# Inner rows of routed-expert tiles 32 to 70 turned by a transposing DMA, and two weight folds a tile from tile 34

## The edit

Tiles 0 to 31 keep the TensorE transposes of he. For tiles 32 to 70 ScalarE and VectorE split he itself, in SBUF, into fp16 halves hs, and SyncE issues one transposing DMA per tile that writes both halves, turned, into hT (eight 128x128 blocks, 256 KB). hs has two buffers, hT three. For all tiles, Ye(t-2) stands in iteration t in place of Ye(t-1), so the loop is one iteration longer, and the store of ye moves along. The folds write to the bank HT, which tiles from 32 on leave free, in two halves, so that two blocks are folded in one iteration: the bias in iteration 34, wut in 35 to 38, wdn in 47 to 50. FOLD_AT no longer includes GpSimd's mixing of wdn; the wdn folds wait for it under the name MIXED_AT. LATE is 60.

```diff
-            hT = sb("hT", [P, 2, 2, HC, P], F16)
+            hs = sb("hs", [P, 2, 2, H], F16)
+            hT = sb("hT", [P, 3, 2, HC, P], F16)
-            XT, Wf, Bf = XB[:, 0:C, :], XB[:, C:2 * C, :].rearrange("p c n -> p (c n)"), XB[:, C, 0:FC]
+            XT, WB = XB[:, 0:C, :], HT[:, :, :].rearrange("p (i c) n -> p i (c n)", i=2)
+            Wf, Bf = [WB[:, i, :] for i in range(2)], WB[:, 0, 0:FC]
-            FOLD_AT = 2 + 14 * 6 + 3 * FC // 2 * 6
-            MID, LATE = 43, 64
+            BY_DMA = 32
+            FOLD_AT = 2 + 14 * 6
+            MIXED_AT = FOLD_AT + 3 * FC // 2 * 6
+            FOLD_UP, FOLD_DN, LATE = 34, 46, 60
+            fold_tiles = {(FOLD_UP if k < FC else FOLD_DN) + 1 + k % FC // 2: k for k in range(0, 2 * FC, 2)}
...
-                        if t >= 1:
-                            sp.wait_ge(s_yc, t)
-                            sp.dma_start(ys_d[(t - 1) * P:t * P, :], ye[:, (t - 1) % 2, :]).then_inc(s_yst[(t - 1) % 2], 16)
+                        if BY_DMA <= t < NE:
+                            sp.wait_ge(s_hl4, BASE_L + t + 1)
+                            sp.wait_ge(s_ye, t - 2)
+                            sp.dma_start_transpose(hT[:, t % 3, :, :, :].rearrange("p l c n -> p (l c) n"),
+                                                   hs[:, t % 2, :, :].rearrange("p l n -> p (l n)")).then_inc(s_hT[t % 2], 16)
+                        if t >= 2:
+                            sp.wait_ge(s_yc, t - 1)
+                            sp.dma_start(ys_d[(t - 2) * P:(t - 1) * P, :], ye[:, t % 2, :]).then_inc(s_yst[t % 2], 16)
...
-                        if t >= 0:
+                        if 0 <= t < BY_DMA:
                             pe.wait_ge(s_he, t + 1)
...
-                        if MID <= t <= MID + 2 * FC:
-                            pe.wait_ge(s_xte, t + 2)
-                            if t == MID:
-                                fold_bias()
+                        if t == FOLD_UP:
+                            fold_bias()
+                        if t in fold_tiles:
+                            k = fold_tiles[t]
+                            if k == FC:
+                                pe.wait_ge(s_bo, MIXED_AT)
+                            pe.wait_ge(s_bv, 1 + k)
+                            fold(k)
+                            fold(k + 1)
+                        if t >= 2:
+                            if t - 2 < BY_DMA:
+                                pe.wait_ge(s_hl4, BASE_L + t - 1)
                             else:
-                                fold(t - MID - 1)
...
+                                pe.wait_ge(s_hT[t % 2], 16 * ((t - 2 - BY_DMA) // 2 + 1))
+                            if t >= 4:
+                                pe.wait_ge(s_yc, t - 3)
+                            product(Ye[t % 2][:, :], hT[:, (t - 2) % 3, :, :, :], 2, experts.pop(t - 2), HC, D).then_inc(s_ye, 1)
...
+                        if t > BY_DMA:
+                            act.wait_ge(s_he, t)
+                            if t - 3 >= BY_DMA:
+                                act.wait_ge(s_hT[(t - 1) % 2], 16 * ((t - 3 - BY_DMA) // 2 + 1))
+                            nc.scalar.copy(hs[:, (t - 1) % 2, HI, :], he[:, (t - 1) % 2, :]).then_inc(s_hh4, 1)
...
+                        if BY_DMA < t <= NE:
+                            dve.wait_ge(s_hh4, t)
+                            nc.vector.tensor_tensor(hs[:, (t - 1) % 2, LO, :], he[:, (t - 1) % 2, :], hs[:, (t - 1) % 2, HI, :],
+                                                    ALU.subtract).then_inc(s_hl4, 1)
```

More of the change, by code:

```diff
@@ L994, in build_program @@
             s_xt, s_xte, s_g, s_u, s_sl4, s_he = (sem(n) for n in ("s_xt", "s_xte", "s_g", "s_u", "s_sl4", "s_he"))
-            s_hT, s_hTe, s_ye, s_yc = (sem(n) for n in ("s_hT", "s_hTe", "s_ye", "s_yc"))
+            s_hT = sems("s_hT", 2)
+            s_ye, s_yc = sem("s_ye"), sem("s_yc")
+            s_hl4, BASE_L = s_ot, NB
+            s_ht4, BASE_T4 = s_st1, 2 * NB
             s_yst = sems("s_yst", 2)
@@ L1016, in small_weights @@
                             sp.dma_start(bias3[:, i:i + 1], as_rows(b, 1)).then_inc(s_w5, 16)
-                    for t in range(-2, NE + 1):
+                    for t in range(-2, NE + 2):
                         if t == 8:
@@ L1071, in fold @@
                         b, w = i % FC, (wut, wdn)[i // FC]
-                        nc.tensor.matmul(Wf, bdiag[:, i // FC, b * P:(b + 1) * P], w[:, b, 0:D],
+                        nc.tensor.matmul(Wf[i % 2], bdiag[:, i // FC, b * P:(b + 1) * P], w[:, b, 0:D],
                                          start=True, stop=True).then_inc(s_bm, 1)
@@ L1076, in fold_bias @@
                         pe.wait_ge(s_bo, FOLD_AT)
+                        pe.wait_ge(s_hl4, BASE_L + BY_DMA)
                         for b in range(FC):
@@ L1081, in _ @@
                     input_rows(0)
-                    before = None
-                    for t in range(NE + 1):
-                        e = pe.value_load(tile_expert[0:1, t:t + 1], min_val=0, max_val=E - 1) if t < NE else None
+                    experts = {}
+                    for t in range(NE + 2):
+                        if t < NE:
+                            e = experts[t] = pe.value_load(tile_expert[0:1, t:t + 1], min_val=0, max_val=E - 1)
                         inner_rows(t - 1)
@@ L1111, in _ @@
                     for t in range(-1, NE + 1):
[L1112 to L1116, removed]
+                        if 1 <= t <= BY_DMA:
+                            act.wait_ge(s_ht4, BASE_T4 + t)
+                            if t >= 4:
+                                act.wait_ge(s_ye, t - 3)
+                            nc.scalar.copy(hT[:, (t - 1) % 3, HI, :, :], HT[:, :, :]).then_inc(s_hh4, 1)
+                        if t > BY_DMA:
[3 more added lines that the diff above has]
+                            nc.scalar.copy(hs[:, (t - 1) % 2, HI, :], he[:, (t - 1) % 2, :]).then_inc(s_hh4, 1)
                         if 0 <= t < NE:
@@ L1145, in largest @@
                                                 apply_absolute_value=True).then_inc(s_bv, 1)
-                    for t in range(-1, NE + 1):
-                        if t >= 1:
+                    for t in range(-1, NE + 2):
+                        if 1 <= t <= BY_DMA:
                             dve.wait_ge(s_hh4, t)
-                            nc.vector.tensor_tensor(hT[:, (t - 1) % 2, LO, :, :], HT[:, :, :], hT[:, (t - 1) % 2, HI, :, :],
-                                                    ALU.subtract).then_inc(s_hTe, 1)
+                            nc.vector.tensor_tensor(hT[:, (t - 1) % 3, LO, :, :], HT[:, :, :], hT[:, (t - 1) % 3, HI, :, :],
+                                                    ALU.subtract).then_inc(s_hl4, 1)
+                        if BY_DMA < t <= NE:
+                            dve.wait_ge(s_hh4, t)
+                            nc.vector.tensor_tensor(hs[:, (t - 1) % 2, LO, :], he[:, (t - 1) % 2, :], hs[:, (t - 1) % 2, HI, :],
+                                                    ALU.subtract).then_inc(s_hl4, 1)
                         if t + 1 < NE:
@@ L1244, in _ @@
                             load(n + 2)
+                    assert count[0] == FOLD_AT, count
                     for i in reversed(range(3)):
                         between_blocks(wdn, D, 1, i)
[L1247 removed]
+                    assert count[0] == MIXED_AT, count
                     pool.wait_ge(s_bv, FC + 1)
```

40 lines of the change are left out of this document (16 added, 24 removed).

## The program it belongs to

```
_, idx = jax.lax.top_k(logits + rb, K)                # K = 2 of E = 8 experts for each row
h = jnp.einsum('bsd,edh->bseh', x, W1) * jax.nn.silu(jnp.einsum('bsd,edh->bseh', x, W3))
expert_out = jnp.einsum('bseh,ehd->bsed', h, W2)      # d = 256, h = 512
```

## Where the time went without the edit

| | |
|---|---|
| median of 3 runs | 1080.74 us (1079.51 to 1081.39) |
| profiled execution, its own time | 1079.54 us |
| its span in the profile | 1077.6 us |
| TensorE busy, share of the span | 92% |
| routed phase, from the first input transpose to the next phase's first matmul | 363.0 to 711.0 us |
| granted TensorE clock in iterations 33 to 70 | 1.00 of full speed |

### Profiler output for the unedited kernel

How to read it: one execution, slowest core, us unless ns; L and a number is a source line. 1 busy time by engine, 2 the same in 40 slices (tenths; PEclk the granted TensorE clock), 3 DMA queues, 4 the chain that set the end, 5 groups by cost and what they waited for, 6 DMA issues and landing times. The chain is left out here.

```text
span 1077.6 us, 27303 instructions
## 1 busy us (share of the span) xinstructions
PE 992.3 (92%) x9430; PEld 771.8 (72%) x9430; DVE 708.8 (66%) x1684; ACT 558.0 (52%) x1139; POOL 547.6 (51%) x737
## 2 busy tenths in 40 slices
PE   4999999769999799999999999949999987999998
PEld 3666666548888566666666666628999976989897
DVE  6999999757777344444444445558888854565653
ACT  5999999723555233333332222335445526766664
POOL 6777777204765489999990393246655301000000
PEclk9999999979999899999999999969999998999999
DMA  4555444346998655544211111323444211111110
GB/s 140 159 161 160 153 154 139 99 152 202 380 376 300 192 177 181 167 162 162 60 60 50 49 51 51 103 75 118 145 139 142 84 50 49 60 41 59 39 50 30
DMA packets 113818, 137.96 MB, mean 128 GB/s; under 512 B 12352, under 2 KB 102432, under 8 KB 111904
## 3 DMA queue, kind: packets, MB, share of 16 engines
q1 hardware_dynamic: 104464, 101.63, 29.9%
q0 software_dynamic: 9232, 34.67, 9.5%
HBM read 83.96 MB, written 52.30 MB: 126 GB/s over the span
## 5 line engine op out<-in xcount | busy, mean ns | idle before, releaser
L1116 ACT CAST hT<-HT 128x512 f16<-128x512 f32 x71 | 41.6, 586 | 185.5 <-PE HT L1058 185.5
L1065 PE MATMUL Ye<-wm,hT 128*128 x852 | 105.2, 273 | 1.7 <-DVE hT L1150 1.5
L1065 PE MATMUL Ge<-wm,xT 128*128 x426 | 104.8, 383 | 1.0 <-DVE xT L1154 1.0
L1065 PE MATMUL Ue<-wm,xT 128*128 x426 | 104.7, 382 | 0.0
L1065 PEld LDWEIGHTS Ye<-wm,hT 128*128 128x128 f16 x852 | 83.0, 98 | 25.9 <-issue 3.1
L936 POOL DMA_INDIRECT xs_d<-ht,slot x64 | 67.2, 1050 | 61.0 <-DVE slot L852 29.7
L1873 ACT ACTIVATE gf<-H,bup,wdesc 128x256 f32<-128x256 f32 x128 | 71.9, 564 | 50.2 <-DVE g L1842 33.8
L1901 PE MATMUL H<-T6s,wm 128*128 128x256 f16 x768 | 95.8, 276 | 1.4 <-DVE T6s L1837 1.4
L1913 PE MATMUL Y<-wm,g 128*128 128x256 f16 x768 | 93.8, 273 | 1.4 <-DVE g L1842 1.4
L1842 DVE SCALAR_TENSOR_TENSOR g<-gf,g 128x512 f16<-128x512 f32 x64 | 44.3, 692 | 69.7 <-ACT g L1878 69.7
L353 DVE TENSOR_REDUCE nmx<-S 128x8 bf16<-128x1024 f32 x64 | 78.4, 1225 | 10.0 <-PE S L532 7.1
(11 more groups left out here) (280 smaller groups left out, 2474.2 us busy)
## 6 DMA issues: line engine op xcount, KB each, us to landing
stage<-in_L_ffn_W_dram SPq DMA_DIRECT2D x24, 512.0 KB, 8.9
xs_d<-zeros SPq DMA_DIRECT2D x36, 256.0 KB, 2.6
ys_d<-ye SPq DMA_DIRECT2D x71, 128.0 KB, 1.7
xe<-xs_d SPq DMA_DIRECT2D x69, 128.0 KB, 2.2
bw<-in_L_ffn_up_weights_dram POOLq DMA_DIRECT2D x7, 1024.0 KB, 5.6
bw<-_L_ffn_down_weights_dram POOLq DMA_DIRECT2D x7, 1024.0 KB, 5.2
xb<-in_x_dram SPq DMA_DIRECT2D x32, 128.0 KB, 2.4
cb<-in_ctx_dram SPq DMA_DIRECT2D x32, 128.0 KB, 2.7
```

The costliest lines, as they stand in the source:

```text
L1065: last = nc.tensor.matmul(bank, left[:, xp, c, :], wm[:, kind, bass.ds(e, 1), wp, c * width:(c + 1) * width], start=i == 0 and c == 0, sto ...
```

## Expected

TensorE, busy 45.57 of 45.57 us, was taken as the bound. Terms -16.7 - 3.0 + 1.0 + 3.8 = -14.9 give 1064.6 from the profiled 1079.54, or 1065.8 from the median; forecast 1065.5 us, range 1059 to 1086.

## Measured

New time over old: 0.9866, so faster.

The changed kernel takes 1065.77 us (median of 5 runs, 1063.4 to 1070.27), the kernel before 1079.81 beside it: a ratio of 0.9866, 95% interval 0.9842 to 0.989. A second series of the changed kernel gave 1066.65 us and 0.988 [0.9863, 0.9896]. The profiled execution has an own time of 1065.77 us and a span of 1063.7, so it is 13.8 us under that of before.

What follows compares the result with a forecast made beforehand.

Steps and rivals of the forecast that it cites:

- its case, a transfer inside its slack: Transposing DMA lands within 5.5 us of issue, so plain iterations do not stall; 1059 to 1072 us, chance 0.65.
- (a): Iterations 33 to 70 lose TensorE's transposes of tiles 32 to 69: 38 x 0.44 = -16.7 us.
- (b): Eight pairs of folds replace sixteen single folds on TensorE: 8.6 us against 11.6, -3.0 us; between 0 and -4.4.
- The margins on GpSimd's side: GpSimd finishes bdiag, wdn and wut ahead of their folds by 3, 15 and 28 us, so TensorE does not wait.
- (c): ScalarE's cast and VectorE's subtraction reading SBUF take 0.62 and 0.69 us, as from PSUM: no cost.
- rival 2: Folds gain nothing and SBUF contention lengthens VectorE's work, even 20% staying inside slack: 1068 to 1072 us, no separate chance.
- (d): The transposing DMA, 38 times, lands in 4.5 us against 5.5 us of slack: no stall.
- The estimate of 3.0 us: Alternative landing time for the 256 KB transposing DMA, from 2.0 us fixed plus 261 GB/s; total near 1062.
- Rival 1: Transfer lands later than its 5.5 us slack, no gain at about 6.1: still faster 0.09, no change 0.05, slower 0.21.
- its rule of half the excess: Each microsecond of landing over 5.5 delays Ye by half: iteration = 4.11 + (L - 5.5)/2.
- (e): Reductions behind iterations 50 and 60 stall 1.2 us twice, net +1.0 us; the phase's end adds +3.8 us.
- The end: At the phase's end Ye(70) waits for its transfer, uncovered by other products: +3.8 us.

Runs made afterwards that it cites:

- the run with spread loads: The changed kernel with the ax and cx loads issued one an iteration in 52 to 57 instead of six at once: 1061.67 us, 0.9831.
- The mended kernel: The changed kernel with reductions behind the split of hs, ax and cx loads spread over 52 to 57, tile 70 turned by TensorE: 1057.52 us, 0.9794.
- the mended kernel from 28 on: The mended kernel with tiles from 28 instead of 32 on turned by DMA: 1062.63 us, 0.9844.
- the order-only kernel: The kernel before with only Ye(t-2) in iteration t and three hT buffers; TensorE turns all tiles, one fold a tile: 1079.79 us, 0.9993.

## Review

### Why the prediction was right, and where it was not

The forecast was 1065.5 us and its case, a transfer inside its slack, is what happened. By its steps, on the profiled executions:

(a) *Transposes gone.* Plain iterations are 4.12 us, as worked out (4.11). -16.7 us holds.

(b) *Folds in pairs.* A pair was sized at 1.08 us with 0.9 as the low bound and costs 0.86: eight of them 6.9 us against 11.6, **-4.7** where -3.0 stood. The reason that was given, pairing, is not the one: single folds gain the same. The margins on GpSimd's side held, but are smaller than counted, 2.0, 11.5 and 22.2 us where 3, 15 and 28 stood. Counted from the last bdiag, GpSimd needs 49.2 us for wdn where it needed 44.6; the prediction took its time as unchanged. With single folds the first margin was gone.

(c) *The splits cost nothing.* From tile 33 on this is nearly so (the median of all 39 is 683 ns, the longest from tile 33 on 1.15 us, inside the slack), and it is wrong as a general claim. The rows it rested on the earlier trace rows were taken beside no products of GpSimd. The bound of 20% for contention in rival 2 was much too low: 0.69 us become up to 7.7. The changed kernel is spared by its choice of tile, which the prediction gave no such reason for: its first split starts at 517.1 us, at the end of the last such run of products, and takes 2.07 us. Moving all tiles, or those from 28 on, cost more than it gave; 29 to 31 as the first tile were not run.

(d) *The transfer.* Sized at 4.5 us, measured 3.0; slack 5.5. The estimate of 3.0 us from the figures of the Trainium skill (DMA: Bandwidth & Descriptors) was the better one here, though the fixed 2.0 us in it are given there for transfers that GpSimd issues and this one is SyncE's. That transposes are as fast as regular transfers, as the Trainium skill has it (Advanced Engine Details and Errata, X-Bar Transpose), is not borne out: 3.0 against 2.3 us, and 1.23 against 0.47 us of queue. Rival 1 did not happen in plain iterations. Transfers later than their slack made the three long ones, but there the lateness counts in full; its rule of half the excess, for an excess in every iteration, no run tested.

(e) *Where slack is smaller.* The stalls came in iterations 52 and 62 on the transfer, as written, but cost 1.7 and 2.0 us, not 1.2 each. The landings there are 4.49 and 4.86 us, so about the 4.5 that was assumed, and Ye starts 1.14 and 1.51 us late, as the sum would have it (1.2, and 1.6 for the longer landing). What has no term in the sum is what follows: from Ye's start to the next Ge are 1.86 and 1.81 us, where a plain iteration has 1.31. And the 4.5 is right there by luck: both transfers met an instruction packet. With the 3.0 us of a plain transfer the sum of (e) gives no stall at all, and the run with spread loads shows 0.69. The third stall, 2.8 us behind ax and cx, was missing in the sum, though the row for it was there: the earlier trace rows has these loads at 4.0 to 5.0 us, and SyncE's queue is in order. The stalls are **+5.1** (6.5 less 1.4 of before) where +1.0 stood. The end costs **+2.3**, not +3.8, as the transfer is 1.5 us shorter.

The sum of what was measured is -16.7 - 4.7 + 5.1 + 2.3 = -14.0, the prediction's -14.9, the span's -13.9. The path was foreseen, but that the total is this near is luck: the folds and the end (1.7 and 1.5 us too dear) covered most of the stalls (4.1 too cheap). The mended kernel shows it from the other side: with the stalls and the end taken away the same mechanism gives -22.

What stays open is the spread of the changed kernel's runs (1063.4 to 1070.3, where before has 1.9 us). The two profiled executions (1065.8 and 1066.8 us) have their packets in the same places and differ by little; none of the far ones was profiled. The longest run also had the lowest mean granted clock of the five (0.972, the others 0.974 to 0.976), and which is the cause is not shown.

### What to carry to other kernels

A transfer that takes over an engine's work is to be checked at the few places where something stands ahead of it, in the order of the engine that feeds it and in its own queue, not in the plain iteration: here the mean was fine and three of 38 iterations took back 6.5 us, which reordering gave back. Before work is moved from PSUM into SBUF, look at whether GpSimd is busy in that stretch; a VectorE operation with two SBUF operands, or one that suddenly runs faster than its shape did, can wait out four of GpSimd's operations in a row. A stall is also dearer than its lateness: here TensorE's product behind it came about 0.5 us later still. And a fold or load that has 0.2 us to spare is a trap for every later edit.

### What the runs showed of the hardware

- A transposing DMA of 256 KB from SBUF to SBUF (eight 128x128 blocks of fp16, two bytes an element) lands in 3.04 us and holds SyncE's queue for 1.23 us; the same bytes copied plainly take 2.3 and 0.47 us.
- A transfer of this kind that is under way when a packet of 16 KB on the instruction queue is served lands after 3.5 to 4.9 us, with the one exception above; issued right behind a load of 1 MB it landed after 6.5 to 8.4 us (all tiles by DMA).
- VectorE's held operation ends 0.55 to 0.57 us after the last of GpSimd's four products, in all twelve cases over 2.5 us with all tiles by DMA. Behind the fourth product there is a gap of 0.07 us, and between the four there is none (504.00 + 1.79 against 505.75). But a gap is not what it takes. In the mended kernel from 28 on, VectorE's operation for tile 28 ends 0.54 us after a product (501.45) that the next follows without one:

```profile
500.18 1.27 POOL L1246 TENSOR_TENSOR bdiag<-bt 128x512 f32<-128x512 f32 x1
500.26 1.73 DVE L1179 TENSOR_TENSOR hs<-he,hs 128x512 f16<-128x512 f32 x1
501.41 1.72 POOL L1248 TENSOR_TENSOR bdiag<-by 128x512 f32<-128x512 f32 x1
```

When VectorE gets in, and when it stands over four, no run separated.

- TensorE's granted clock fell to 0.50, the 1.2 GHz level, after a wait of 0.66 us at the bias fold of the order-only kernel; at the same fold without the wait, in the kernel before, it stayed at 1.00 (565 to 571.5 us). The iteration took 2.3 us more.
